# First cross-attention of a decoder: fp32 value products replaced by three products of high and low F32R terms

## The diff under test

The tokens are loaded into one buffer and split into a high term (ScalarE, rounded to F32R) and a low term (GpSimd, the rest), four chunks at a time. The exponentials of each step are split in the same way: ScalarE writes `p_high` by a Copy, VectorE the rest `p_low`. `weigh` makes three F32R products for each half instead of one fp32 product. Three kinds of copies out of PSUM (`take_sums`, `take_queries`, `take_turned`) go from VectorE's list to ScalarE's. VectorE writes the rest of a step after it has scaled the scores of the next one. `qsq` shares the memory of `qn`.

```diff
--- before.py
+++ after.py
@@ -418,7 +418,9 @@
     with Net(nc) as n:
         ctx_high = [ctx_high, n.sb("ctx_high1", [D, S], F32R)]
         ctx_low = [ctx_low, n.sb("ctx_low1", [D, S], F32R)]
-        ctxN = [n.sb(f"ctxN{u}", [SP_MAX, CH, D]) for u in range(2)]
+        tokens = n.sb("tokens", [SP_MAX, CH, D])
+        tok_high = n.sb("tok_high", [SP_MAX, CH, D], F32R)
+        tok_low = n.sb("tok_low", [SP_MAX, CH, D], F32R)
         sq = n.sb("sq", [SP_MAX, 2, 512])
         kss = n.sb("kss", [SP_MAX, CH, HEADS])
         ksd = n.sb("ksd", [SP_MAX, CH, HEADS])
@@ -426,15 +428,17 @@
         bias = [n.sb(f"bias{u}", [SP_MAX, CH]) for u in range(2)]
         q_in = n.sb("q_in", [D, L])
         qs = n.sb("qs", [L, HEADS, HD0])
-        qsq = n.sb("qsq", [L, HEADS, HD0])
         qss = n.sb("qss", [L, HEADS])
         qsd = n.sb("qsd", [L, HEADS])
         qrs = n.sb("qrs", [L, HEADS])
         qn = n.sb("qn", [L, HEADS, HD0])
+        qsq = qn
         qblk = n.sb("qblk", [D, HEADS // 2, 2, L])
         qp_high = [n.sb(f"qp_high{u}", [D, HEADS * L], F32R) for u in range(2)]
         qp_low = [n.sb(f"qp_low{u}", [D, HEADS * L], F32R) for u in range(2)]
         p = [n.sb(f"p{j}", [SP_MAX, HALF]) for j in range(4)]
+        p_high = [n.sb(f"p_high{j}", [SP_MAX, HALF], F32R) for j in range(3)]
+        p_low = [n.sb(f"p_low{j}", [SP_MAX, HALF], F32R) for j in range(2)]
         acc = [n.sb(f"acc{j}", [SP_MAX, HALF]) for j in range(2)]
         oraw = n.sb("oraw", [D, HALF])
         rden = n.sb("rden", [L, 2, HEADS // 2])
@@ -443,7 +447,11 @@
         knb = n.ps("knb", 1)
         qb = n.ps("qb", 1)
 
-        s_ctx = [n.sem(f"s_ctx{u}") for u in range(2)]
+        s_tokens = n.sem("s_tokens")
+        s_tok_high = n.sem("s_tok_high")
+        s_tok_low = n.sem("s_tok_low")
+        s_high = n.sem("s_p_high")
+        s_low = n.sem("s_p_low")
         s_ahead = n.sem("s_ahead")
         s_ctx_in = n.sem("s_ctx_in")
         s_ctx_high = n.sem("s_ctx_high")
@@ -484,6 +492,7 @@
         LATE_OUT, QUERIES, TURNS, ABSORBS, OUT = 0, 2, 4, 6, 10
 
 
+        TOKEN_STEPS, LAST_TOKEN_STEP = (18, 22), 2
         FIRST_NORM = 3
         norms_at = [[] for s in range(NS)]
         for i in range(NS):
@@ -523,24 +532,25 @@
                 sp.dma_start(ctx_in[:, :], ctxT_d[bass.ds(b, 1), :, :].rearrange("b d s -> (b d) s"))\
                   .then_inc(s_ctx_in, 16)
 
-            def load(b, u):
-                sp.dma_start(ctxN[u][0:SP_FULL, :, :].rearrange("p c d -> p (c d)"),
+            def load(b):
+                if not (isinstance(b, int) and b == 0):
+                    sp.wait_ge(s_tok_low, 3 * b)
+                sp.dma_start(tokens[0:SP_FULL, :, :].rearrange("p c d -> p (c d)"),
                              ctxN_d[bass.ds(b, 1), 0:SP_FULL * CH * D].rearrange("b (p n) -> (b p) n", p=SP_FULL))\
-                  .then_inc(s_ctx[u], 16)
-                sp.dma_start(ctxN[u][SP_FULL:SP_MAX, 0:S % CH, :].rearrange("p c d -> p (c d)"),
-                             ctxN_d[bass.ds(b, 1), SP_FULL * CH * D:S * D]).then_inc(s_ctx[u], 16)
+                  .then_inc(s_tokens, 16)
+                sp.dma_start(tokens[SP_FULL:SP_MAX, 0:S % CH, :].rearrange("p c d -> p (c d)"),
+                             ctxN_d[bass.ds(b, 1), SP_FULL * CH * D:S * D]).then_inc(s_tokens, 16)
 
             load_turned(1)
-            load(0, 0)
-            load(1, 1)
+            load(0)
+            load(1)
             for dst, src in ahead:
                 sp.dma_start(dst, src).then_inc(s_ahead, 16)
             with sp.Fori(0, (B - 2) // 2) as i:
                 for u in range(2):
                     sp.wait_ge(s_ctx_low, 2 * i + u + 1)
                     load_turned(2 * i + u + 2)
-                    sp.wait_ge(s_pv, NS * (2 * i + u + 1))
-                    load(2 * i + u + 2, u)
+                    load(2 * i + u + 2)
             sp.wait_ge(s_ahead, 16 * len(ahead))
 
         def batches(eng, batch):
@@ -640,11 +650,21 @@
                 c = s % CH
                 if c == 0 and not (isinstance(b, int) and b == 0 and s == 0):
                     pe.wait_ge(s_oraw, 2 * b + s // CH)
-                pe.wait_ge(s_exp, NS * b + s + 1)
+                if s % 4 == 0 and s < CH:
+                    pe.wait_ge(s_tok_low, 3 * b + s // 4 + 1)
+                pe.wait_ge(s_high, NS * b + s + 1)
+                r = rows(c)
+                halves = [slice(a * 4 * L, (a + 1) * 4 * L) for a in range(2)]
                 for a in range(2):
-                    t = pe.matmul(pvb[:, a, 0:4 * L], ctxN[u][0:rows(c), c, :],
-                                  p[s % 4][0:rows(c), a * 4 * L:(a + 1) * 4 * L],
-                                  start=(c == 0), stop=(c == CH - 1))
+                    pe.matmul(pvb[:, a, 0:4 * L], tok_high[0:r, c, :], p_high[s % 3][0:r, halves[a]],
+                              start=(c == 0), stop=False)
+                for a in range(2):
+                    pe.matmul(pvb[:, a, 0:4 * L], tok_low[0:r, c, :], p_high[s % 3][0:r, halves[a]],
+                              start=False, stop=False)
+                pe.wait_ge(s_low, NS * b + s + 1)
+                for a in range(2):
+                    t = pe.matmul(pvb[:, a, 0:4 * L], tok_high[0:r, c, :], p_low[s % 2][0:r, halves[a]],
+                                  start=False, stop=(c == CH - 1))
                 t.then_inc(s_pv, 1)
 
             def batch(b, u, nth, prep=True, tail=True):
@@ -657,7 +677,6 @@
                     score(b, u, s)
                     if s == FIRST_NORM and prep:
                         pe.wait_ge(s_ctx_low, b + 1)
-                        pe.wait_ge(s_ctx[1 - u], 32 * nth)
                     for i in norms_at[s][:1] if prep else []:
                         key_norm_unit(b + 1, 1 - u, i)
                     if s >= LAG:
@@ -681,7 +700,6 @@
                     key_norm_unit(0, 0, i)
                 else:
                     {"q": query_unit, "t": turn_unit, "a": absorb_unit}[what](-1, i)
-            pe.wait_ge(s_ctx[0], 32)
             batches(pe, batch)
             for s in range(NS - LAG, NS):
                 weigh(B - 1, 1, s)
@@ -698,6 +716,44 @@
                     act.wait_ge(s_free, ITEMS * (j - 1))
                 act.activation(ctx_high[u][:, :], ctx_in[:, :], ACT.Copy).then_inc(s_ctx_high, 1)
 
+            def keep_high_weights(b, s):
+
+                r = rows(s % CH)
+                act.wait_ge(s_exp, NS * b + s + 1)
+                if not (isinstance(b, int) and b == 0 and s < 3):
+                    act.wait_ge(s_pv, NS * b + s - 2)
+                act.activation(p_high[s % 3][0:r, :], p[s % 4][0:r, :], ACT.Copy).then_inc(s_high, 1)
+
+            def take_sums(b, half, read):
+
+                act.wait_ge(s_pv, NS * b + CH * (half + 1))
+                if read is not None:
+                    act.wait_ge(s_qunit, read)
+                act.activation(oraw[:, :].rearrange("p (a n) -> p a n", a=2), pvb[:, :, 0:4 * L],
+                               ACT.Copy).then_inc(s_oraw, 1)
+
+            def take_queries(b, i):
+                act.wait_ge(s_qunit, unit(b, i) + 1)
+                h = 8 * (i - QUERIES)
+                act.activation(qs[:, h:h + 8, :].rearrange("l h e -> l (h e)"), qb[0:L, 0, :],
+                               ACT.Copy).then_inc(s_qfree, 1)
+
+            def take_turned(b, i):
+
+                act.wait_ge(s_qunit, unit(b, i) + 1)
+                src = qb[:, 0, 0:4 * L].rearrange("p (a l) -> p a l", a=4)
+                g = 4 * (i - TURNS)
+                act.activation(qblk[0:HD0, g:g + 4, 0, :], src[0:HD0], ACT.Copy)
+                act.activation(qblk[HD0:D, g:g + 4, 1, :], src[HD0:D], ACT.Copy).then_inc(s_qfree, 1)
+
+            def keep_high_tokens(j, g):
+
+                c, r = 4 * g, rows(4 * g)
+                act.wait_ge(s_tokens, 32 * (j + 1))
+                if not (isinstance(j, int) and j == 0):
+                    act.wait_ge(s_pv, NS * (j - 1) + CH + c + 4)
+                act.activation(tok_high[0:r, c:c + 4, :], tokens[0:r, c:c + 4, :], ACT.Copy).then_inc(s_tok_high, 1)
+
             def keep_high_absorbed(b, u, i):
                 act.wait_ge(s_qunit, unit(b, i) + 1)
                 act.activation(qp_high[u][:, 4 * L * (i - ABSORBS):4 * L * (i - ABSORBS + 1)], qb[:, 0, 0:4 * L],
@@ -726,13 +782,26 @@
                     r = rows(c)
                     if s == 0:
                         act.wait_ge(s_bias, b + 1)
+                    if s == LAG and tail:
+                        take_sums(b - 1, 1, unit(b, LATE_OUT))
+                    if s == CH + LAG:
+                        take_sums(b, 0, unit(b, QUERIES) if tail else None)
                     for i in norms_at[s][:1] if prep else []:
                         square(b + 1, i)
                     act.wait_ge(s_free, ITEMS * b + item_of[s] + 1)
                     act.activation(p[s % 4][0:r, :], p[s % 4][0:r, :], ACT.Exp,
```

(75 more changed lines are left out.)

## The computation

```python
B, L, DIM = 16, 100, 128; S = 1444; HEADS, HEAD_DIM = 16, 64
qh = rms_norm(split(q @ Wq)); kh = rms_norm(split(kv @ Wk)); vh = split(kv @ Wv)
scores = einsum('bhld,bhsd->bhls', qh, kh) / sqrt(HEAD_DIM)
scores = where(mask, scores, NEG_INF)
attn = softmax(scores, axis=-1)
o = einsum('bhls,bhsd->bhld', attn, vh)
return o.transpose(0, 2, 1, 3).reshape(b, l, HEADS * HEAD_DIM) @ Wo
```

## Where the time went without the edit

| what | value |
|---|---|
| measured, median of 3 runs | 2737.41 us (2735.1 to 2746.13) |
| the profiled execution | 2738.15 us |
| its span in the trace | 2736.1 us |
| PE (TensorE matmul) busy | 2546.7 us, 93% |
| DVE (VectorE) busy | 1691.5 us, 62% |
| ACT (ScalarE) busy | 1326.9 us, 48% |
| POOL (GpSimd) busy | 977.2 us, 36% |

### Its profile

The page is one execution under the profiler, slowest core; times in us unless marked ns, Lnnn a source line. Parts: engine busy times, 40 slices in busy tenths (PEclk is TensorE's granted clock), DMA queues, the critical chain, the costliest instruction groups (busy, mean ns, idle before and its releaser), DMA issues. The chain is left out here.

```text
span 2736.1 us, 43310 instructions
## 1 busy us (share of the span) xinstructions
PE 2546.7 (93%) x13772; PEld 1811.2 (66%) x13772; DVE 1691.5 (62%) x3264; ACT 1326.9 (48%) x2152; POOL 977.2 (36%) x579
## 2 busy tenths in 40 slices
PE   8789999999999999999999969778999999998797
PEld 8757777777777777777777758534455454453675
DVE  5766565665566656666566568886776776764212
ACT  0045444554455445545455346415655556565443
POOL 1025555555554555455555622132122121120211
PEclk6589999999999999999999979869999999998898
DMA  3020000000000000000000000033233232230000
GB/s 95 1 90 4 19 23 23 22 0 22 22 23 0 22 23 22 10 12 22 23 11 0 1 1 1 0 116 88 56 76 82 52 83 66 64 76 1 1 0 12
DMA packets 24484, 86.42 MB, mean 32 GB/s; under 512 B 8203, under 2 KB 10696, under 8 KB 23640
## 3 DMA queue, kind: packets, MB, share of 16 engines
q1 hardware_dynamic: 23920, 84.98, 12.0%
q10 hardware_dynamic: 432, 0.07, 0.0%
HBM read 48.61 MB, written 0.82 MB: 18 GB/s over the span
## 5 line engine op out<-in xcount | busy, mean ns | idle before, releaser
L794 POOL TENSOR_TENSOR acc<-acc,p 120x800 f32<-120x800 f32 (+1 forms) x320 | 607.9, 1900 | 536.1 <-ACT p L732 527.3
L645 PE MATMUL pvb<-p,ctxN 120*128 120x400 f32 (+1 forms) x1536 | 582.2, 501 | 3.2 <-DVE oraw L884 3.1
L871 DVE TENSOR_TENSOR p<-ring,krs 120x800 f32<-120x800 f32 (+1 forms) x384 | 378.7, 988 | 268.0 <-PE ring L635 237.8
L711 ACT ACTIVATE sq<-knb 121x512 f32<-121x512 f32 (+1 forms) x372 | 222.4, 598 | 548.6 <-PE knb L567 330.2
L1727 ACT ACTIVATE c_p<-c_ring 120x400 f32<-120x400 f32 (+1 forms) x768 | 344.7, 501 | 270.4 <-PE c_ring L1649 270.4
L732 ACT ACTIVATE p<-p,bias 120x800 f32<-120x800 f32 (+1 forms) x384 | 366.8, 957 | 151.7 <-DVE p L871 150.2
L645 PEld LDWEIGHTS pvb<-p,ctxN 120*128 120x128 f32 (+1 forms) x1536 | 288.9, 189 | 148.7 <-issue 5.0
L1839 DVE TENSOR_REDUCE c_mx<-c_aux 128x1 f32<-128x480 f32 (+3 forms) x624 | 358.4, 648 | 3.8 <-PE c_aux L1631 0.9
L633 PE MATMUL ring<-qp_high,ctx_high 128*120 128x400 f32 (+1 forms) x768 | 337.6, 440 | 8.9 <-DVE p L871 8.9
L1649 PE MATMUL c_ring<-c_qstack,c_kstack 97*120 97x400 f32 (+1 forms) x768 | 251.1, 408 | 23.8 <-ACT c_p L1727 16.3
L635 PE MATMUL ring<-qp_high,ctx_low 128*120 128x400 f32 (+1 forms) x768 | 265.5, 346 | 0.0
(11 more groups left out here) (247 smaller groups left out, 3921.5 us busy)
## 6 DMA issues: line engine op xcount, KB each, us to landing
c_kstack<-c_khigh SPq DMA_DIRECT2D x128, 180.5 KB, 3.8
ctx_in<-in_ctxT SPq DMA_DIRECT2D x16, 722.0 KB, 4.1
c_ctxT<-in_ctxT SPq DMA_DIRECT2D x16, 722.0 KB, 4.1
c_kstack<-c_klow SPq DMA_DIRECT2D x64, 180.5 KB, 3.8
ctxN<-in_ctxN SPq DMA_DIRECT2D x16, 720.0 KB
w_up<-in_w_up SPq DMA_DIRECT2D x2, 2048.0 KB
w_down<-in_w_down SPq DMA_DIRECT2D x1, 2048.0 KB
w_down<-in_w_down SPq DMA_DIRECT2D x1, 1024.0 KB
```

What stands on the lines that cost most here:

```text
L645: t = pe.matmul(pvb[:, a, 0:4 * L], ctxN[u][0:rows(c), c, :], p[s % 4][0:rows(c), a * 4 * L:(a + 1) * 4 * L], start=(c == 0), stop=(c == C ...
L794: pool.tensor_tensor(acc[half][0:r, :], acc[half][0:r, :], p[s % 4][0:r, :], ALU.add).then_inc(s_acc, 1)
L871: dve.tensor_tensor(p[s % 4][0:r, :].rearrange("p (a h l) -> p a h l", a=2, h=4), ring[0:r, 2 * (i % 2):2 * (i % 2) + 2, 0:4 * L].rearrang ...
```

## Timing with the edit

Slower: a run takes 11.3% more time than it did.

The changed kernel takes 3050.86 us (median of 4 runs, 3050.25 to 3051.69) against 2738.31 before: a ratio of 1.1129, with a 95% interval of 1.1109 to 1.1149. All of the loss lies in the first cross-attention, which is called the stage here.

What follows compares the result with a forecast made beforehand. TensorE was taken to bound the first cross-attention, busy for 1368.8 of 1386 us. From 2737 us, 96 saved on products and 48 added in new waits gave 2689, about 2690 us, range 2650 to 2750.

Steps and rivals of the forecast that it cites:

- The saving on TensorE: Value products of a step in the first cross-attention: 1.35 to about 1.1 us, 0.25 us saved 384 times, 96 us.
- The price of the new work: Added per step: ScalarE's rounding 0.96 us, priced like its exponential; VectorE's rest 0.99 us, priced like its scaling.
- 3 us of new waits in a batch row, 48 us in all: TensorE's new waits in the first cross-attention, for key squares and copied value sums; half the 96 us gain kept.
- The stated way to lose: VectorE and ScalarE waits around the single key-norm bank reach 7.5 us a batch row, 120 us: 2761 us; slower 0.19.

## Looking back

### Why the prediction was wrong

The prediction was 2690 us, faster, with a range of 2650 to 2750. The kernel took 3050.9 us. Below, the stage is the first cross-attention, 1394 us before and 1708 after; it has 16 batch rows, each with two halves of 12 steps.

**The saving on TensorE: right for the products, a third of it to be seen.** The prediction took the value products of a step from 1.35 to 1.1 us, 96 us over 384 steps. The changed kernel's trace has them at 1.10 us when TensorE is fed and at full clock. But TensorE's busy time in the stage, less what the lower clock adds (137.0 us, an estimate that is worked out below), is 1476.9 - 137.0 = 1339.9 us, against 1375.3 - 4.6 = 1370.7 before, so about 31 us less. TensorE stops 241 times in the stage where it stopped 23 times before. The last record before a stop counts for its full 0.35 us, where in a stream the next one starts after 0.18. That can explain some 218 x 0.17 = 37 us of the difference, again an estimate.

**The price of the new work: the rounding right, the rest mis-sized.** ScalarE's rounding to `p_high` was priced at 0.96 us and took 0.87. VectorE's rest `p_low` was priced like its scaling of the scores, 0.99 us, and took 1.41 us on average: 384 x 0.42 = 161 us that the tally of VectorE's load lacked. With GpSimd's additions cut to 8 columns it took 1.09 us. (The copies taken off VectorE were put at 4.5 us a batch row; the trace of the kernel before has them at 5.6: two of 0.99 us, two of 0.69 and four of 0.57.) The scaling was the wrong neighbour to price by, since it reads one of its large inputs from PSUM, while the rest reads both from SBUF, as GpSimd's addition does. The changed kernel shows the collision directly:

```profile
1053.09 3.81 POOL L837 TENSOR_TENSOR ctx_low<-ctx_in,ctx_high 128x1444 fp32r<-128x1444 f32 x1 [1.96 <-ACT ctx_high L717]
...
1054.81 2.94 DVE L964 TENSOR_TENSOR p_low<-p,p_high 121x800 fp32r<-121x800 f32 x1
```

GpSimd's instruction ends at 1056.90 and the rest at 1057.75, 0.85 us later, about what a rest takes by itself (0.97 us at the shortest). It is no single case: 196 of the 384 rests come ready while a GpSimd instruction runs, and all 196 end 0.85 or 0.86 us after it, whatever was left of it; the 180 that meet none take 0.98 us. The rest of a step can start 0.87 us after its exponential at the earliest, in the middle of GpSimd's 1.9 us addition of the same exponential. The Trainium skill, page "SBUF — State Buffer", section "Who interferes with whom", says that a VectorE instruction with two SBUF inputs and a GpSimd instruction that reads SBUF exclude each other, the later one waiting for the whole of the other. The trace agrees, with these 0.85 us. But this was not the main cause: cutting GpSimd's additions to 8 of 800 columns gave back 62 us of 313, and cutting the rests themselves to 8 columns 106.

**The step that failed: 3 us of new waits in a batch row, 48 us in all.** TensorE's idle time in the stage grew from 19 to 231 us, 212 us and not 48. The prediction named two of the places, the copy of the value sums (`oraw`) behind ScalarE's exponential and rounding, and the key-square sums behind the rest in VectorE's list. It then put 3 us on the new waits without a working, right after finding that each engine's load stayed under TensorE's. Load was the wrong measure. By what TensorE waited for, 79 us went to ScalarE's squares of the key norms, 60 to the copy of the value sums and 34 to rests; before the change these were 0 and 3 us for the first two. Cutting the rounding to 8 of 800 columns took 231 us of work from ScalarE and gave 66 us, in a single run. Putting the copy of the value sums back into VectorE's list, 32 copies of 0.98 us, gave 126 us. Putting the key-square sums ahead of the rest as well, with no work removed, gave another 90 us. So the main cause of the 313 us is the place of short steps in two in-order lists: these two moves alone undo 215 us of it, 3051 to 2835. The copy changes its engine as well as its place by the first move, and an earlier place for it in ScalarE's own list was not tried; with the rounding cut, TensorE's wait for the copy still came to 42 us.

**What the sum had no term for: the clock.** Before the change TensorE ran the stage at the full 2.4 GHz but for 10 us. Afterwards it was at 1.2 GHz for 314 us. At the end of one half TensorE is busy for 0.75 us of the two from 995 to 997 and for 0.96 of the next two. From about 1000 us on its level is the lower one, for some 10 us in which it is busy without a break and a 400-column product takes 0.334 us where it takes 0.184 at full clock (medians over the stage). It is busy for 305 of the 314 us; at that ratio they cost 305 x (1 - 0.184 / 0.334), about 137 us, or 132 more than before (an estimate from the traces). With it the 314 us of the stage divide into 212.4 us more idle time and 132.4 us for the clock, less 30.8 us of work.

The Trainium skill, page "TensorE: Matmul & The Clock Gate", section "What's actually happening", says that the engine's activity of late sets which of the two levels it gets. The trace agrees: 32 of the 47 stretches at the lower level begin in the third step of a half. In 31 of them TensorE waits there for the copied value sums, after it was fed in pieces. Moving that copy left the idle time nearly the same (231 to 205 us) but left 2 of these 32 stretches and cut the half-clock time from 314 to 89 us. So what a wait costs by way of the clock depends on where it falls; how much of that is its closeness to other waits was not separated.

**The stated way to lose: a part of what came.** The prediction said that waits between VectorE and ScalarE around the single key-norm bank could reach 7.5 us a batch row and give 2761 us. TensorE's waits at that bank came to 79 us, 5 us a batch row, so they alone did not reach it. All its added idle time was 212 / 16 = 13 us a batch row, as the value sums and the rests came on top, and the clock cost 8 more, which the prediction did not foresee.

What stays open: with both moves the kernel is still 97 us above the one before, with TensorE idle for 134 us of the stage and 96 us at half clock. With the copy moved and the rests cut to 8 columns it is still 36 us above, at 2774 us, so something besides the rests has a part in the remainder: the rounding in ScalarE's list, the other two copies or the splitting of the tokens, which were not separated. Moving the other two copies back, or spreading the key norms over two banks, was not tried.

### What to carry to other kernels

When an engine that is nearly full gets less work, look at the lists of the engines that feed it, not at their busy shares: ask for every step on which the full engine waits what now stands ahead of that step in its list, above all a wait, a table load or a long step, and keep copies that free a buffer in front. Price an elementwise step by one that reads from the same memories, and check what GpSimd runs when it comes ready. And count a stretch in which TensorE is half idle at more than its idle time, since the 3 to 10 us after it may run at half clock, as they did here 47 times.

### What the runs showed of the hardware

- A half-filled stretch can take the clock down, without any long pause: the two waits inside the 6 us shown were 1.66 and 1.46 us long, TensorE was busy for 2.88 us of the 6, and the lower level then held for about 10 us of continuous work. At the lower level a 400-column F32R product took 0.33 us against 0.18, so 1.8 times and not 2 times as long.
- Rests on VectorE took 0.97 us alone and up to 2.95 us beside GpSimd, and GpSimd's additions rose from 1.90 to 2.02 us on average. The two don't share: each of the 196 rests that came ready while a GpSimd instruction ran ended 0.85 us behind it, however much of it was left.
- Shortening the rest to 8 columns did not always free it, as a short rest waits for GpSimd's instruction too: in the kernel with the copy back on VectorE its median was still 0.61 us, against 0.16 us in the one with the copy on ScalarE.
